# A graph network on one core: SyncE and ScalarE fetch some source-node rows one by one beside GpSimd's gathers

## The chip, the core and the metric

The kernel runs on one core of a Trainium2 chip. The metric is the device time of one execution, in microseconds (us). Three runs of the kernel before lay between 18106.76 and 18142.97 us, with a median of 18109.13 us. Engines are named as in the profile: PE (TensorE, with PEld for its weight loads), DVE (VectorE), ACT (ScalarE), POOL (GpSimd) and SP (SyncE). A "q" behind an engine's name means its sequencer: register instructions, waits and the issuing of DMAs.

## What is computed

A graph has N = 12,500 nodes with D = 32 float32 features and E = 200,000 directed edges, sorted by destination. Four layers follow one another, each with a normalization in front and the old features added behind. In each, every edge reads the row of features of its source node, and the sums over the edges of one destination are formed:

```
L0: neigh = segment_sum(h[src], dst) / max(count, 1);   relu([h, neigh] @ W + b)
L1: w_e = MLP(edge features), a 32 x 32 matrix per edge; six times:
    msg_e = out[src_e] @ w_e;  m = relu(segment_sum(msg, dst) + conv_bias);  out = GRU(m, out)
L2: (1 + eps) * h + segment_sum(relu(h[src] + edge features), dst)
L3: normalized sum over edges and self loops
```

So the edges are swept nine times: once for L0, six times for L1 and once each for L2 and L3.

## The kernel before

**Tiles and groups.** 128 edges make a tile (EDGES), one edge on each partition; ten tiles (GT) make a group. There are 1,563 tiles in G = 157 groups, the last with three tiles. A sweep is one call of dense_sweep(kind, feat_in, feat_out). Kind 0 is L0, kind 1 one of the six steps with the recurrence (GRU) of L1, kinds 2 and 3 are L2 and L3. The features lie in DRAM as a table of N rows of 128 bytes, written by the sweep before.

**The gather.** On POOL, lines 1071 to 1077, each tile has one indirect DMA: from feat_in it fetches 128 rows, with the indices in a column of src_idx, into tile j of buffer g % 4 of xe (which is xg for kinds 1 to 3, and a part of gb for kind 0). Each adds 16 to the semaphore e_ga[g % 4]. Ahead of group g, POOL waits on e_s1 until the sums of group g - 4 are through, so that the buffer is free: it can be some three groups ahead of the sums. Who needs a group waits for `gathered(g)`, the count for all groups so far in that buffer: DVE in spread (line 1102) and messages (line 1127), PE in outer (line 1268) and sums (line 1319).

**The rest of a step.** Each engine runs a loop over steps s that was unrolled in Python, with one group per step, and the engines meet by semaphores alone:

- Kind 1: DVE spreads the gathered rows into xm (line 1106), PE multiplies them with the hidden edge features (line 1265), ACT evacuates (line 1438), PE combines (line 1283), folds and chains, ACT evacuates sums into cp (line 1411).
- Kinds 0, 2, 3: DVE makes a membership matrix (line 1123), for kind 2 also the messages (lines 1129 and 1133); PE sums (line 1324) and carries the last sum on (line 1331); ACT evacuates into cp (line 1413). In kind 0 ACT also makes the hidden edge features, three relus (line 1421) and a store (line 1424); in kind 2 it copies edge features into a bank (line 1430).
- SP, in this order: it loads edge data for the next group (features: lines 1024, 1027 and 1030), then stores cp to DRAM (store: line 1036 loads the address into a register after waiting for cp, line 1037 issues the DMA), then, in about every sixth step, it loads a chunk of 500 nodes' sums (line 1053) and stores a chunk of new features (line 1063, in kind 3 line 1060).

**Around the sweeps.** Each ends with close: semaphores are cleared, and all engines meet at a barrier (line 139). Ahead of the first sweep, a block (lines 1528 to 1563) normalizes the input on DVE while SP loads two tables (srow, lines 1555 and 1557) and small weights (lines 1561 and 1562); then SP waits for the features and stores them to feat (store_whole, line 1520).

Of the kernel before, what the change touches and what calls it, by code (L numbers as in the profile page):

```python
# [22 lines left out]
GT = 10  # L23
# [11 lines left out]
CB = 4  # L35
CN = P * CB
PAD_DST = 1 << 20
WIN = 128
# [8 lines left out]
def bass_gnn(nc, x, srcg, src_t, dst_t, dst_rows, ef_e, ef_t, w0, b0, lin0, lin0_b, en1, en1_b,  # L47
# [3 lines left out]
    with ExitStack() as ctx:  # L51
# [910 lines left out]


        c_sum = sb("c_sum", [P, 2, CB, D + 2])
        c_agg = sb("c_agg", [P, 2, CB, D])
# [12 lines left out]

        def gathered(g):

            return 16 * sum(n_tiles(k) for k in range(g % 4, g + 1, 4))

# [3 lines left out]
        def dense_sweep(kind, feat_in, feat_out):  # L986
# [31 lines left out]
            with nc.Block() as block:  # L1018
                @block.sync
                def _(sp):  # L1020
# [19 lines left out]
                    for s in range(last_step + 1):  # L1040
                        if s + 1 < G:
                            features(s + 1, (s + 1) % 2)
                        if 0 <= s - lag < G:
                            store(s - lag)
                        c = chunk_at(s, -1)
                        if c is not None:
                            last = sums_for(c) - 1
                            sp.wait_ge(e_st[last % 2], 16 * (last // 2 + 1))
                            if kind < 2:
                                wait(sp, n_tr, n_turn * (c - 2) + 1)  # L1050
                            else:
                                wait(sp, n_pre, c - 1)
                            sp.dma_start(c_sum[:, c % 2, :, :] if kind == 0 else c_agg[:, c % 2, :, :],
                                         table[CN * c:CN * c + CN, :].rearrange("(p b) d -> p b d", p=P)
                                         ).then_inc(n_ld[c % 2], 16)
                        c = chunk_at(s, store_at)
                        if c is not None:
                            sp.wait_ge(n_hs, c + 1)
                            if kind == 3:
                                sp.dma_start(out[CN * c:CN * c + CN, :].rearrange("(p b) d -> p (b d)", p=P),  # L1060
                                             in_chunk(xcur, c).rearrange("p b d -> p (b d)")).then_inc(n_fs, 16)
                            else:
                                sp.dma_start(feat_out[CN * c:CN * c + CN, :].rearrange("(p b) d -> p (b d)", p=P),
                                             in_chunk(hcur, c).rearrange("p b d -> p (b d)")).then_inc(n_fs, 16)
# [4 lines left out]
                @block.gpsimd  # L1069
                def _(pool):  # L1070
                    for g in range(G):
                        wait(pool, e_s1, g - 3)
                        for j in range(n_tiles(g)):
                            t = GT * g + j
                            pool.indirect_dma_start(out=xe[:, g % 4, j, 0:D], out_offset=None, in_=feat_in[:, :],  # L1075
                                                    in_offset=bass.IndirectOffsetOnAxis(ap=src_idx[:, t:t + 1], axis=0)
                                                    ).then_inc(e_ga[g % 4], 16)
                    for r in range(4):
                        pool.wait_ge(e_ga[r], gathered(G - 4 + (r - G) % 4))  # L1079

                @block.vector
                def _(dve):
# [13 lines left out]
                    def spread(g):  # L1096
# [4 lines left out]
                                          ps[7][:, None, 0:W].to_broadcast([128, GT, W]), ALU.is_equal).then_inc(e_oh, 1)  # L1101
                        dve.wait_ge(e_ga[r], gathered(g))
                        for j in range(nt):
# [13 lines left out]
                    def messages(g):  # L1117
                        b, r, nt = g % 2, g % 4, n_tiles(g)
                        wait(dve, e_s1, g - 1)
                        if kind == 0:  # L1120
                            dve.tensor_copy(xe[:, r, :, D:D + 1].rearrange("p j o -> p (j o)"),
# [4 lines left out]
                        if kind == 2:  # L1126
                            dve.wait_ge(e_ga[r], gathered(g))
                            dve.wait_ge(e_hr, g + 1)
# [123 lines left out]
                def _(pe):  # L1252
# [4 lines left out]
                    def outer(g):  # L1257
# [9 lines left out]
                        wait(pe, e_sx, g)  # L1267
                        pe.wait_ge(e_ga[r], gathered(g))
                        for j in range(0, nt, 4):
# [46 lines left out]
                    def sums(g):  # L1316
                        b, r = g % 2, g % 4
                        pe.wait_ge(e_mat, g + 1)
                        pe.wait_ge(e_ga[r], gathered(g))
                        if kind == 2:  # L1320
# [82 lines left out]
                def _(act):  # L1403
# [84 lines left out]
                    for s in range(last_step + 1):  # L1488
                        if s < G:
# [4 lines left out]
                            if kind == 2:  # L1494
                                edges_to_psum(s)
                        if kind == 1 and 0 <= s - 1 < G:
                            g = s - 1
# [15 lines left out]
                    if kind == 0:  # L1513
                        for b in range(2):
                            act.wait_ge(e_hs[b], 16 * len(range(b, G, 2)))
            close((*edge_sems, *chunk_sems), e_ga)

# [7 lines left out]
        with nc.If(is_dense > 0):  # L1525
            nc.all_engine_barrier()
            srow = sb("srow", [128, 2, SL])
            with nc.Block() as block:
# [25 lines left out]
                def _(sp):  # L1554
                    sp.dma_start(srow[:, 0, :], slotnode0[0:1, 0:128 * SL].rearrange("o (g a) -> (o g) a", a=SL)
                                 ).then_inc(m_ra, 16)
                    sp.dma_start(srow[0:G - 128, 1, :], slotnode0[0:1, 128 * SL:G * SL].rearrange("o (g a) -> (o g) a", a=SL)
                                 ).then_inc(m_ra, 16)
                    sp.wait_ge(e_w1, 2)
                    for j in range(2):  # L1560
# [290 lines left out]
```

## Time and profile before

| What | Value |
|---|---|
| median of 3 runs | 18109.13 us (18106.76 to 18142.97) |
| the profiled execution, its own time | 18106.61 us |
| its span, first to last instruction | 18105.1 us |
| instructions in the span | 293742 |
| mean granted TensorE clock | 0.838 of full speed |
| busy: PE, DVE, ACT, POOL | 74%, 40%, 35%, 73% |
| DMA packets, bytes | 926392, 1085.22 MB |

Times in the rows are us from the start of the span unless marked ns. The idle time in brackets or behind a bar is that of the engine just before the instruction, and behind the arrow stands what ended it. "issue" means that the engine waited for nothing that the profile shows. The span and the time of the profiled execution differ by 1.5 us.

### The profile page before, as it was taken

To read this page: it belongs to the slowest core of one execution; us is meant where nothing else is said; L and a number is where in the kernel's file an instruction comes from. 1 tells how busy PE (TensorE), PEld (TensorE's weight loads), DVE (VectorE), ACT (ScalarE), POOL (GpSimd) and SP (SyncE) were. 2 spreads that over 40 slices of the span, in tenths; PEclk is the share of its full clock that TensorE was granted. 3 is DMA by queue.
4 is the path that set the end of the run, shared out by engine and by line. 5 is a ranking of instruction groups with operands and counts; after the bars stand their busy time and mean duration, and the time that the engine had idled before them with its cause. 6 is when DMAs were issued, how large, how long until landed. Compare 5 with 4: busy or idle time off the path is not lost. (4 is left out here: it accounts for less than half of the span.)

```text
span 18105.1 us, 293742 instructions
## 1 busy us (share of the span) xinstructions
PE 13363.7 (74%) x105838; PEld 9699.6 (54%) x105838; DVE 7286.3 (40%) x14618; ACT 6261.3 (35%) x17806; POOL 13289.3 (73%) x14083
## 2 busy tenths in 40 slices
PE   4777788888888888888888888888888333333333
PEld 4666566565565565655566565556566333333333
DVE  2111255554555455545555455545555222211111
ACT  0111245454454454444455445444455100000000
POOL 5777777776777677767777677767777677777777
PEclk9999999998999899989999899989999555555555
DMA  2333222222222222222222222222222111111111
GB/s 73 83 83 82 75 70 71 68 71 64 71 70 70 65 70 70 70 66 69 70 70 71 64 70 70 69 65 69 70 71 70 33 30 30 30 24 17 16 17 16
DMA packets 926392, 1085.22 MB, mean 60 GB/s; under 512 B 457883, under 2 KB 773734, under 8 KB 924966
## 3 DMA queue, kind: packets, MB, share of 16 engines
q1 hardware_dynamic: 452214, 731.96, 12.9%
q0 software_dynamic: 450144, 231.37, 9.6%
q10 hardware_dynamic: 22608, 102.90, 1.4%
q8 instruction: 892, 14.61, 0.3%
q14 instruction: 534, 4.37, 0.1%
HBM read 919.56 MB, written 145.58 MB: 59 GB/s over the span
## 5 line engine op out<-in xcount | busy, mean ns | idle before, releaser
L1075 POOL DMA_INDIRECT xg<-feat,src_idx x12504 | 11811.5, 945 | 4167.5 <-issue 3870.7
L1265 PE MATMUL bank<-xm,ehg 128*128 128x384 f32 x18756 | 7063.1, 537 | 1498.0 <-DVE xm L1106 1496.9
L1106 DVE SCALAR_TENSOR_TENSOR xm<-bank,rank_t,xg 128x384 f32<-128x384 f32 x9378 | 5425.6, 614 | 3134.6 <-DMA xg<-feat,src_idx 1911.3
L1265 PEld LDWEIGHTS bank<-xm,ehg 128*128 128x128 f32 x18756 | 3856.5, 210 | 4232.9 <-issue 1245.6
L1438 ACT ACTIVATE gb<-bank 128x384 f32<-128x384 f32 x9378 | 4602.3, 492 | 3373.7 <-PE bank L1265 3316.4
L1324 PE MATMUL bank<-xg,gb 128*128 128x32 f32 x6252 | 1390.0, 401 | 2529.0 <-DVE xg L1133 1282.7
L1324 PEld LDWEIGHTS bank<-xg,gb 128*128 128x128 f32 x6252 | 1356.9, 331 | 2576.0 <-issue 2218.7
L1075 POOL DMA_INDIRECT gb<-feat,src_idx x1563 | 1475.2, 944 | 563.9 <-issue 475.7
L1283 PE MATMUL bank<-gb,w 128*32 128x120 f32 x60288 | 1744.7, 268 | 7.8 <-ACT tp L1455 7.8
L1413 ACT ACTIVATE cp<-bank 128x32 f32<-128x32 f32 (+1 forms) x471 | 93.5, 198 | 4488.3 <-PE bank L1331 4473.2
L1446 ACT ACTIVATE sx<-bank 32x36 f32<-32x36 f32 (+1 forms) x3768 | 704.3, 187 | 2536.7 <-PE bank L1294 2503.0
L1283 PEld LDWEIGHTS bank<-gb,w 128*32 128x32 f32 x60288 | 1503.9, 110 | 58.8 <-issue 31.9
L1123 DVE TENSOR_TENSOR gb<-bank,dstrel_t 128x1280 f32<-128x1280 f32 x471 | 695.3, 1482 | 1030.9 <-PE bank L1324 1030.8
L1324 PE MATMUL bank<-gb 128*128 128x34 f32 x3126 | 696.2, 406 | 460.2 <-issue 372.6
L1324 PEld LDWEIGHTS bank<-gb 128*128 128x128 f32 x3126 | 678.8, 331 | 568.6 <-issue 475.7
L1271 PEld LDWEIGHTS bank<-onehot,xg 128*128 128x128 f32 (+1 forms) x5628 | 746.1, 172 | 300.0
L1311 PE MATMUL bank<-en_bd,eft 65*128 65x256 f32 x1570 | 727.7, 650 | 41.0 <-DMA eft<-in_ef_t 41.0
L1271 PE MATMUL bank<-onehot,xg 128*128 128x48 f32 (+1 forms) x5628 | 718.9, 247 | 0.0
L1311 PEld LDWEIGHTS bank<-en_bd,eft 65*128 65x128 f32 x1570 | 501.4, 331 | 172.4 <-issue 41.1
L1129 DVE TENSOR_TENSOR xg<-xg,bank 128x320 f32<-128x320 f32 (+1 forms) x157 | 76.1, 485 | 1181.8 <-DMA xg<-feat,src_idx 1177.8
L1421 ACT ACTIVATE ehg<-bank 128x512 f32<-128x512 f32 (+1 forms) x471 | 213.8, 526 | 706.2 <-PE bank L1311 706.2
L1191 DVE TENSOR_TENSOR c_rz<-bank,bias_ih 125x256 f32<-125x256 f32 x150 | 63.7, 425 | 848.6 <-PE bank L1366 848.6
(176 smaller groups left out, 5453.7 us busy)
## 6 DMA issues: line engine op xcount, KB each, us to landing
ehg<-ehid SPq DMA_DIRECT2D x942, 640.0 KB
xg<-feat,src_idx POOLq DMA_INDIRECT x12504
ehid<-ehg ACTq DMA_DIRECT2D x157, 640.0 KB, 3.0
eft<-in_ef_t SPq DMA_DIRECT2D x157, 160.0 KB, 3.1
ehg<-in_ef_e SPq DMA_DIRECT2D x157, 160.0 KB
gb<-feat,src_idx POOLq DMA_INDIRECT x1563
nodesum<-cp SPq DMA_DIRECT2D x1256, 16.0 KB
feat<-hcur SPq DMA_DIRECT2D x200, 62.5 KB
```

Of the source, the lines that this page charges most:

```text
L1075: pool.indirect_dma_start(out=xe[:, g % 4, j, 0:D], out_offset=None, in_=feat_in[:, :], in_offset=bass.IndirectOffsetOnAxis(ap=src_idx[:, ...
L1106: dve.scalar_tensor_tensor(xm[:, t % 4, :].rearrange("p (i w) -> p i w", w=W), ps[7][:, None, 0:W].to_broadcast([128, D, W]), rank_t[:, t: ...
L1123: dve.tensor_tensor(member[:, b, :, :], ps[7][:, None, 0:WIN].to_broadcast([128, GT, WIN]), dstrel_t[:, GT * g:GT * g + GT, None].to_broad ...
L1265: pe.matmul(ps[t % 3][:, 0:D * W], lhsT=ehg[:, b, KF * j:KF * j + KF], rhs=xm[:, t % 4, :], start=True, stop=True).then_inc(e_pt, 1)
L1271: last = pe.matmul(ps[4][0:D * k, W * j:W * (j + k)], lhsT=xg[:, r, j:j + k, :].rearrange("p j d -> p (j d)"), rhs=onehot[:, b, W * j:W * ...
L1283: last = pe.matmul(ps[5][D * c:D * c + D, 0:SL], lhsT=w2[:, k + c, :], rhs=gb[:, b, k + c, :], start=(k == 0), stop=(k == D - 4))
L1311: last = pe.matmul(ps[q // 2][:, 2 * KF * (q % 2):2 * KF * (q % 2) + 2 * KF], lhsT=eft[:, b, EDGES * q:EDGES * q + EDGES], rhs=en1_bd[:, : ...
L1324: last = pe.matmul(ps[4 + 2 * b][:, 0:DW], lhsT=member[:, b, j, :], rhs=xe[:, r, j, :], start=(j == 0), stop=(j == n_tiles(g) - 1))
L1413: act.activation(cp[:, b, 0:DW], ps[4 + 2 * b][:, 0:DW], ACT.Copy).then_inc(e_cp, 1)
L1421: last = act.activation(ehg[:, b, 4 * KF * q:4 * KF * q + k], ps[q][:, 0:k], ACT.Relu)
L1438: act.activation(gb[:, b, :, W * j:W * j + W], ps[t % 3][:, 0:D * W].rearrange("p (i w) -> p i w", w=W), ACT.Copy).then_inc(e_g, 1)
L1446: last = act.activation(cols(sx4[rows, b, :]), cols(ps[4][rows, 0:SL]), ACT.Copy)
```

## The change

In every eighth group, from group 8 to group 152 (19 groups a sweep), POOL leaves out the gather of the last tile, and in kinds 0, 2 and 3 that of the last two. These tiles' rows are fetched one row per DMA: in each step of the eight before such a group SP issues 16 row DMAs (gather_rows with q = 0), and in kinds 0, 2 and 3 ACT issues 16 for the second tile (q = 1). In kind 1 ACT issues none. Sixteen node indices at a time are loaded into registers from a new table row_idx. The rows land in rows_in, from which DVE copies a tile of them into the place in xe where the gather would have put it (rows_to_group). DVE and PE wait for that copy (rows_there) besides the gathers. Before the first sweep, SP fills row_idx with two DMAs from the table src_t of indices, read across its rows, and waits for them.

```diff
+ROW_PERIOD = 8
+ROWS_A_STEP = 16
...
+        n_row_tiles = (G - 2) // ROW_PERIOD
+        row_idx = sb("row_idx", [n_row_tiles, 2, EDGES], i32)
+        rows_in = sb("rows_in", [EDGES, 2, 4, D])
...
-        def gathered(g):
-
-            return 16 * sum(n_tiles(k) for k in range(g % 4, g + 1, 4))
+        def row_tile(g):
+
+            k = g // ROW_PERIOD - 1
+            return k if g % ROW_PERIOD == 0 and 0 <= k < n_row_tiles else None
+
+        def n_row_queues(kind):
+            return 1 if kind == 1 else 2
+
+        def n_gathers(g, kind):
+
+            return n_tiles(g) - (n_row_queues(kind) if row_tile(g) is not None else 0)
+
+        def gathered(g, kind):
+
+            return 16 * sum(n_gathers(k, kind) for k in range(g % 4, g + 1, 4))
+
+        def gather_rows(eng, q, kind, s, feat_in):
+
+            k, part = divmod(s, ROW_PERIOD)
+            first = ROWS_A_STEP * part
+            if q >= n_row_queues(kind) or k >= n_row_tiles or first >= EDGES:
+                return
+            if part == 0:
+                wait(eng, r_cp[q], k - 3)
+            for e in range(first, min(first + ROWS_A_STEP, EDGES), 16):
+                _, nodes = nc.values_load_multi_w_load_instructions(
+                    row_idx[k:k + 1, q, e:e + 16], engines=(eng.engine,), min_val=0, max_val=N - 1,
+                    skip_runtime_bounds_check_because="the transfer checks its own bounds")
+                for i in range(16):
+                    eng.dma_start(rows_in[e + i:e + i + 1, q, k % 4, :], feat_in[bass.ds(nodes[i], 1), :]
+                                  ).then_inc(r_ld[q][k % 4], 16)
+
+        def rows_to_group(dve, g, kind, t):
+
+            k = row_tile(g)
+            if k is not None:
+                for q in range(n_row_queues(kind)):
+                    dve.wait_ge(r_ld[q][k % 4], 16 * EDGES * (k // 4 + 1))
+                    dve.tensor_copy(t[:, g % 4, GT - 1 - q, 0:D], rows_in[:, q, k % 4, :]).then_inc(r_cp[q], 1)
+
+        def rows_there(eng, g, kind):
+            k = row_tile(g)
+            if k is not None:
+                for q in range(n_row_queues(kind)):
+                    eng.wait_ge(r_cp[q], k + 1)
...
                         if s + 1 < G:
                             features(s + 1, (s + 1) % 2)
+                        gather_rows(sp, 0, kind, s, feat_in)
                         if 0 <= s - lag < G:
                             store(s - lag)
...
-                        for j in range(n_tiles(g)):
+                        for j in range(n_gathers(g, kind)):
...
-                        dve.wait_ge(e_ga[r], gathered(g))
+                        rows_to_group(dve, g, kind, xg)
+                        rows_there(dve, g, kind)
+                        dve.wait_ge(e_ga[r], gathered(g, kind))
...
                         wait(dve, e_s1, g - 1)
+                        rows_to_group(dve, g, kind, xe)
...
-                        pe.wait_ge(e_ga[r], gathered(g))
+                        rows_there(pe, g, kind)
+                        pe.wait_ge(e_ga[r], gathered(g, kind))
...
                             if kind == 2:
                                 edges_to_psum(s)
+                        gather_rows(act, 1, kind, s, feat_in)
...
-            close((*edge_sems, *chunk_sems), e_ga)
+            close((*edge_sems, *chunk_sems, *row_sems), e_ga)
...
+                    with nc.allow_non_contiguous_dma(reason="one transposed index table"):
+                        for q in range(2):
+                            first = GT * ROW_PERIOD + GT - 1 - q
+                            sp.dma_start(row_idx[:, q, :],
+                                         src_t.rearrange("p t -> t p")[first:first + GT * ROW_PERIOD * (n_row_tiles - 1) + 1:
+                                                                       GT * ROW_PERIOD, :]).then_inc(r_ix, 16)
+                    sp.wait_ge(r_ix, 32)
                     sp.wait_ge(e_w1, 2)
```

## Rows read from the trace of the kernel before

**Rows 1.** The page's parts 1 and 2: busy time, and the clock by slices.

```profile
PE 13363.7 (74%) x105838; PEld 9699.6 (54%) x105838; DVE 7286.3 (40%) x14618; ACT 6261.3 (35%) x17806; POOL 13289.3 (73%) x14083
...
PEclk9999999998999899989999899989999555555555
```

**Rows 2.** POOL in order of time: the ends of sweeps one and two (start, duration).

```profile
2104.53 0.94 POOL L1075 DMA_INDIRECT gb<-feat,src_idx  x1 [0.30 <-issue]
2136.06 0.94 POOL L1075 DMA_INDIRECT xg<-feat,src_idx  x1 [30.59 <-POOLq L139]
...
4087.27 0.94 POOL L1075 DMA_INDIRECT xg<-feat,src_idx  x1 [0.30 <-DMA xg<-feat,src_idx]
4132.47 0.94 POOL L1075 DMA_INDIRECT xg<-feat,src_idx  x1 [44.26 <-POOLq L139]
```

**Rows 3.** All gathers, line 1075: durations in ns (min/median/max), first and last start.

```profile
L1075 POOL DMA_INDIRECT xg<-feat,src_idx x12504: 938/944/2244, 2136.1 to 18083.5; - x199
L1075 POOL DMA_INDIRECT gb<-feat,src_idx x1563: 940/944/1295, 154.2 to 2104.5; - x196
```

**Rows 4.** Busy time of each engine in three sweeps (kinds 0, 1, 2), clock, DMA share, GB/s.

```profile
154.20:2105.50 1951.30, 1488.66 (x5186) 1222.85 (x5186) 324.22 (x708) 261.84 (x715) 1475.24 (x1563) 1.00 0.30 82
2136.00:4088.20 1952.20, 1712.04 (x15337) 1162.98 (x15337) 1015.82 (x2048) 968.08 (x2719) 1476.14 (x1563) 0.93 0.27 70
...
14157.90:16110.40 1952.50, 720.22 (x3414) 687.15 (x3415) 419.14 (x734) 87.02 (x334) 1476.28 (x1563) 0.50 0.16 30
```

**Rows 5.** Two steps of kind 1 in order of time, DVE and SP among all engines.

```profile
6007.66 5.63 DVE L1106 SCALAR_TENSOR_TENSOR xm<-bank,rank_t,xg 128x384 f32<-128x384 f32 x10 [4.81 <-DMA xg<-feat,src_idx]
...
6010.08 0.34 SPq L1027 DMA_DIRECT2D ehg<-ehid  x1
...
6020.13 5.63 DVE L1106 SCALAR_TENSOR_TENSOR xm<-bank,rank_t,xg 128x384 f32<-128x384 f32 x10 [6.39 <-DMA xg<-feat,src_idx]
...
6021.11 0.35 SPq L1037 DMA_DIRECT2D nodesum<-cp  x1
```

**Rows 6.** SP's store, lines 1036 and 1037: durations in ns (min/median/max).

```profile
L1036 SPq TENSOR_LOAD <-gbase_i x1413: 262/271/1009, 186.8 to 18091.7; - x177
L1036 SPq FUSED_REGOPS  x1413: 147/152/164, 187.3 to 18092.1; - x177
...
L1037 SPq FUSED_REGOPS  x1413: 37/37/48, 187.5 to 18092.4; - x177
L1037 SPq MOVE nodesum<-cp x1413: 29/29/42, 187.6 to 18092.5; - x177
L1037 SPq DMA_DIRECT2D nodesum<-cp x1413: 332/344/405, 187.7 to 18092.5; - x177
```

**Rows 7.** The block ahead of the first sweep in order of time: SP, and PE after srow.

```profile
112.51 0.32 SPq L1557 DMA_DIRECT2D srow<-slotnode  x1
...
114.91 0.47 PE L1550 MATMUL bank<-ident,srow 128*120 128x128 f32 x1 [57.54 <-DMA srow<-slotnode]
...
115.69 0.28 SPq L1562 DMA_DIRECT2D en_bd<-in_en_b  x1
116.01 0.31 SPq L1561 DMA_DIRECT2D en_bd<-in_en  x1
...
136.52 0.28 SPq L1520 DMA_DIRECT2D feat<-hcur  x1
```

**Rows 8.** DMA queues (packets, MB, share of 16 engines), and SP's wait for the store of 3,125 rows.

```profile
q1 hardware_dynamic: 452214, 731.96, 12.9%
q0 software_dynamic: 450144, 231.37, 9.6%
...
SPq L1528 <- DMA feat<-hcur: 15.9, 1, 15.9
```

**Rows 9.** Kind 0: ACT in one step, and DVE's SBUF-to-SBUF copies of line 1121 by form.

```profile
1001.88 1.36 ACT L1421 ACTIVATE ehg<-bank 128x512 f32<-128x512 f32 x3 [4.21 <-PE bank L1311]
...
L1121 DVE COPY gb<-w_t 128x10 f32<-128x10 f32 x157 | 29.8, 190 | 179.4 <-PE bank L1324 179.4
```

More of the change, by code:

```diff
@@ L960, in store_features @@
             sp.wait_ge(m_st, 16 + n)
+        n_row_tiles = (G - 2) // ROW_PERIOD
+        row_idx = sb("row_idx", [n_row_tiles, 2, EDGES], i32)
+        rows_in = sb("rows_in", [EDGES, 2, 4, D])
+        r_ld = [[sem(f"rows_in{q}{k}") for k in range(4)] for q in range(2)]
+        r_cp = [sem(f"rows_copied{q}") for q in range(2)]
+        r_ix = sem("row_indices_in")
+        row_sems = (*r_ld[0], *r_ld[1], *r_cp)
         c_sum = sb("c_sum", [P, 2, CB, D + 2])
@@ L1078, in _ @@
                     for r in range(4):
-                        pool.wait_ge(e_ga[r], gathered(G - 4 + (r - G) % 4))
+                        pool.wait_ge(e_ga[r], gathered(G - 4 + (r - G) % 4, kind))
                 @block.vector
@@ L1126, in messages @@
                         if kind == 2:
-                            dve.wait_ge(e_ga[r], gathered(g))
+                            rows_there(dve, g, kind)
+                            dve.wait_ge(e_ga[r], gathered(g, kind))
                             dve.wait_ge(e_hr, g + 1)
@@ L1318, in sums @@
                         pe.wait_ge(e_mat, g + 1)
-                        pe.wait_ge(e_ga[r], gathered(g))
+                        rows_there(pe, g, kind)
+                        pe.wait_ge(e_ga[r], gathered(g, kind))
                         if kind == 2:
```

## The prediction

> **What bounds the kernel now.** The page's busy shares come first [rows 1]: PE 74%, POOL 73%, nothing near 100%, so the shares alone don't tell. The order of time on POOL does [rows 2]. A gather starts, lasts 0.94 us, 0.30 us pass, and the next starts. The last gather of sweep one starts at 2104.53 us, the first of sweep two at 2136.06 and its last, the 1,563rd, at 4087.27: 1951.2 us for 1,562 distances, 1.249 us each. A gather lasts 0.94 us in the median in both groups of them [rows 3], and the sweeps of the three kinds shown take 1951.3, 1952.2 and 1952.5 us from first to last gather [rows 4], though PE is busy 1489, 1712 and 720 us in them and its clock is granted in full, at 0.93 and at 0.50. So POOL never waits for anybody inside a sweep: the nine sweeps are 9 x 1,562 x 1.249 = 17,558 us of the span of 18,105, and the rest is the start, the barriers and the tails. The consumers wait for it: DVE stands idle 4.81 and 6.39 us for the gather ahead of a group of kind 1 [rows 5]. A gather left out is thus worth its whole distance, 1.249 us, as long as nobody else needs more time than POOL.
>
> **What is removed.** G = 157 gives (157 - 2) // 8 = 19 groups with fetched rows. Six sweeps of kind 1 lose 19 gathers each, three others 38 each: 6 x 19 + 3 x 38 = 228 gathers, 228 x 1.249 = **284.8 us**. POOL's mean pace falls from 12.49 us a group to (1,563 - 19) x 1.249 / 157 = 12.28 in kind 1 and (1,563 - 38) x 1.249 / 157 = 12.13 in the others. These are the times that each engine's step must now stay under.
>
> **What SP gets.** In 152 steps of each sweep: one load of 16 indices and 16 row DMAs, placed between features and store. The nearest rows for a row DMA are SP's own store with a register address [rows 6]: FUSED_REGOPS 0.037, MOVE 0.029, the DMA. The DMA of a single row (line 1562) takes 0.28 us, and the next instruction starts 0.04 us after its end [rows 7]. With three gaps of 0.04: 0.037 + 0.029 + 0.28 + 0.12 = 0.47 us a row, 7.5 us for sixteen. Bounds: 0.32 without register work (5.1 us in all), 0.53 with the 0.344 us of the larger store (8.5). No trace shows a load of 16 registers. One register takes 0.27 us [rows 6]; from below one such load with its gap, 0.3, from above sixteen, 16 x 0.31 = 5.0. The code asks for 16 neighbouring words of one partition in one call, so I take one load plus 15 times what a MOVE with its gap may cost (0.04), 0.9 us. SP's own step is the store's five instructions and asserts with gaps, some 1.2 us, and features, 0.34 to 0.43: 1.6. Sum: 7.5 + 0.9 + 1.6 = **10.0 us**, under 12.13 and 12.28.
>
> What is queued behind the rows on SP is the store of cp, then chunk loads and stores. In kind 1, features went out at 6010.08 and the next store at 6021.11, when ACT had made cp [rows 5]; SP only waited in between. Rows from 6010.5 to 6018.9 end before. The last sixteen land some 2 us after issue (srow: issued 112.51, used 114.91 [rows 7]), near 6021, and DVE wanted to go on at 6020.13, or 1.2 us earlier since a gather is gone. So every eighth group DVE may be late by 1 to 2 us. PE was busy 1712 us of 1952 in such a sweep [rows 4], 10.9 us a group, so some 1.3 us come back in each group after that, and POOL runs up to three groups ahead: nobody makes it wait. I put this at zero; uncovered, it would cost 6 x 19 x 2 = 228 us.
>
> **What ACT gets** in kinds 0, 2 and 3: the same 8.4 us. Its fullest step is that of kind 0: relus 1.36 us [rows 9], a store of about 0.34 as on SP, the copy to cp 0.2, gaps 0.3. 8.4 + 2.2 = 10.6 us, under 12.13. PE's carry and SP's store wait for that copy to cp; it came after the sums of the same step anyway, so it isn't later while 10.6 fits.
>
> **DVE's copies**, 228 of 0.19 us (line 1121, 128 partitions from SBUF to SBUF [rows 9]), fall into its idle time: zero. Do they hold POOL up? In sweep one 157 such copies ran beside the gathers, whose median is the same 944 ns as without them [rows 3]: zero again. The Trainium skill (SBUF — State Buffer, section "SBUF: two separate sides") says the opposite of such copies: a float32 copy within SBUF on VectorE locks GpSimd out of the port by which it writes descriptors. By that rule up to 228 x 0.19 = 43 us would come off the gain; the trace does not agree.
>
> **The index table, ahead of sweep one.** Two transfers read 19 x 128 words of 4 bytes each, none next to another: 4,864 pieces. SP issues them after line 1557 at 112.8 and now waits for them before the small loads and the store of feat, which went out at 136.52 [rows 7]; that cover is 23 us. What is behind SP's wait: that store, the barrier, all of sweep one. No row shows 4-byte pieces. From below, the 3,125 rows of feat took 15.9 us [rows 8], 5.1 ns each: 25 us. The gathers' queue is nearer, since its rows are small and scattered too: 9.6% of 16 x 18,105 us over 14,067 x 128 rows is 15.4 ns of one DMA engine for a row; if the pieces don't spread over engines, 4,864 x 15.4 = 75 us. From above, q1's mean packet, 12.9% of 16 x 18,105 us / 452,214 = 83 ns: 404 us. I take 75: nineteen partitions divide badly among 16 engines, and size and scatter are those of the gathered row. From 115 (after srow has landed) to 190, then 2.5 us for the end and the small loads, so the store goes out at 192.5 instead of 136.5: **+56 us** (+6 with the lower bound, +385 with the upper).
>
> **Sum**, against the profiled execution's 18,106.6 us: 18,106.6 - 284.8 + 56 = 17,878, say **17,880**. That execution lies 2.5 us under the median of the runs; I leave that. A measurement of this kernel can tell some 0.2% (36 us) from no change.
>
> **Rivals.**
>
> *SP's queue becomes the bound* (slower). If the 16 indices cost sixteen loads, 5.0 us, SP's step is 7.5 + 5.0 + 1.6 = 14.1 us. A sweep then takes 152 x 14.1 + 5 x 12.4 = 2205 us, 254 more than now, nine times: 18,106.6 + 2,286 + 56 = 20,450. It decides from a step of 12.39 us on, where the sweeps' gain just pays for the table. For it: the one load seen costs 0.27. Against: one call for neighbouring words. Chance 0.14.
>
> *The load grows with its indices, but less*: each costs two thirds of a single load with its gap (0.31), 0.2 us, 3.2 in all. SP's step is 12.3, a sweep 152 x 12.3 + 62 = 1932 (19 less), ACT's in kind 0 is 12.9, that sweep 2023 (72 more): 18,106.6 - 8 x 19 + 72 + 56 = 18,083, no change. That is between one load and sixteen, and no row speaks for it. Chance 0.07. The Trainium skill (Runtime: NRT & Kernel Launch, section "Instruction fetch mechanics") gives about 200 ns a register even in bulk, for loads from HBM; ours come from SBUF, and the trace has only single ones.
>
> *The table is dear*: 83 ns a piece, +385: 18,106.6 - 284.8 + 385 = 18,207. Against: that mean is of packets mostly far larger. Chance 0.06.
>
> *PE takes over in kind 1*, and the 114 gathers there give nothing: 18,106.6 - 142.4 + 56 = 18,020. For it: 1712 of 1952 us busy, and a clock of 0.93 [rows 4]. Against: DVE's idle 4.8 and 6.4 us in each group. Chance 0.03.
>
> **How the numbers follow.** The forecast has 0.70. Its own range is 17,828 (table at 5.1 ns) to some 17,950 (table at 30 ns). With the rivals at 18,020 and 18,083 it makes 0.80, so the range is 17,820 to 18,090; the two dearer ones are left out. Faster by over 0.2%: 0.70 + 0.03, and parts of the load's and the table's cases (0.04): 0.77. Within 0.2%: 0.05. Slower: 0.14, and the rest of the table's case: 0.18.
>
> **What would show it.** Line 1075 has 12,314 + 1,525 = 13,839 gathers, still 1.249 us apart, with nothing but issue between them; a sweep of kind 1 lasts 1927 us from first to last gather, one of the others 1904. SP's row DMAs last 0.28 us at a distance of 0.47, the load of 16 indices about 0.9. The first gather starts near 210 us instead of 154. It is wrong if POOL's gathers show waits of microseconds for PE (then a consumer is late: look at DVE's wait for the rows, and at SP's or ACT's steps of over 12.1 us), or if the first gather is far from 210.

## The result and the profile of the changed kernel

The changed kernel takes **17,913.0 us**, the median of 4 runs (17,898.6 to 17,928.2), against 18,108.4 us for the kernel before: a ratio of 0.9888, 95% interval 0.9871 to 0.9905, or 195 us less. The profiled execution is the longest of the four: 17,928.2 us, with a span of 17,926.3.

The busy times and the clock (the page's parts 1 and 2, answering [rows 1]): POOL has 228 instructions less, DVE as many more. No share tells of a new bound.

```profile
PE 13312.1 (74%) x105838; PEld 9694.1 (54%) x105838; DVE 7341.6 (41%) x14846; ACT 6239.6 (35%) x17806; POOL 13103.3 (73%) x13855
```

The gathers, now line 1127 (durations in ns, min/median/max, first and last start; answering [rows 3]), and POOL in order of time where sweeps one and two end (answering [rows 2]):

```profile
L1127 POOL DMA_INDIRECT xg<-feat,src_idx x12314: 941/947/2227, 2142.7 to 17905.2; - x199
L1127 POOL DMA_INDIRECT gb<-feat,src_idx x1525: 941/947/1297, 162.4 to 2088.4; - x191
```

```profile
162.44 1.30 POOL L1127 DMA_INDIRECT gb<-feat,src_idx  x1 [96.28 <-POOLq L141]
...
2088.42 0.94 POOL L1127 DMA_INDIRECT gb<-feat,src_idx  x1 [0.30 <-issue]
2142.67 0.95 POOL L1127 DMA_INDIRECT xg<-feat,src_idx  x1 [53.30 <-POOLq L141]
...
4073.90 0.95 POOL L1127 DMA_INDIRECT xg<-feat,src_idx  x1 [0.30 <-issue]
4121.57 0.94 POOL L1127 DMA_INDIRECT xg<-feat,src_idx  x1 [46.72 <-issue]
```

12,314 + 1,525 = 13,839 gathers, as counted. The first starts at 162.44 us; before, it was 154.2 [rows 3]. Sweep two takes 4073.90 - 2142.67 = 1931.2 us for 1,543 distances, 1.252 each. Sweep one does not fit: 1926.0 us for 1,524 distances are 1.264 each, and the tail behind it, from the last gather to the next sweep's first, is 54.3 us, where it was 31.5 [rows 2].

The same three sweeps by windows (PE, PEld, DVE, ACT, POOL busy, clock, DMA share, GB/s; answering [rows 4]):

```profile
162.40:2089.40 1927.00, 1459.48 (x5113) 1210.63 (x5113) 323.75 (x736) 246.20 (x703) 1443.12 (x1525) 1.00 0.30 82
2142.70:4074.90 1932.20, 1700.80 (x15332) 1157.44 (x15332) 1022.55 (x2066) 965.18 (x2716) 1461.41 (x1544) 0.93 0.27 71
14066.30:15974.80 1908.50, 720.40 (x3415) 687.33 (x3415) 424.74 (x771) 87.00 (x334) 1443.18 (x1525) 0.50 0.16 31
```

The first and the third window have the same 1,525 gathers, but the first, kind 0, is 18.5 us longer. Here is where to look.

What SP and ACT issue (answering [rows 6]): the loads of 16 indices on line 1013, the row DMAs on line 1017.

```profile
L1013 SPq TENSOR_LOAD <-row_idx x1368: 972/1003/3085, 162.9 to 17850.3; - x196
L1013 ACTq TENSOR_LOAD <-row_idx x456: 1181/1206/3332, 171.3 to 17848.7; - x152
```

```profile
L1017 SPq FUSED_REGOPS  x21888: 37/37/52, 164.3 to 17857.9; - x199
L1017 SPq MOVE rows_in<-feat x21888: 29/29/42, 164.4 to 17858.0; - x199
L1017 SPq DMA_DIRECT2D rows_in<-feat x21888: 224/228/804, 164.5 to 17858.0; - x199
...
L1017 ACTq DMA_DIRECT2D rows_in<-feat x7296: 222/223/545, 173.4 to 17856.3; - x198
```

One step of SP in kind 1 shows sixteen of them at once, between features of one group and of the next (in order of time; answering SP's rows of [rows 5]), and the waits of DVE (kinds 1 to 3 together) and of SP's queue show what stays idle:

```profile
6149.67 0.36 SPq L1078 DMA_DIRECT2D ehg<-ehid  x1
6151.41 6.44 SPq L1017 DMA_DIRECT2D rows_in<-feat  x16
```

```profile
DVE xg L1026 <- DMA rows_in<-feat: 668.1, 106, 22.9
```

```profile
SPq L1087 <- ACT cp L1469: 2578.6, 848, 13.7
```

6.44 / 16 = 0.40 us a row. SP still waits for cp 2578.6 us in the 6 x 157 = 942 steps of kind 1, 2.7 us a step of 12.3: by that it is busy some 9.5 us a step.

The block ahead of the first sweep (SP in order of time, and SP's wait on line 1627; answering [rows 7]):

```profile
112.27 15.56 SPq L1621 DMA_DIRECT2D row_idx<-in_src_t  x2
143.31 0.33 SPq L1627 DMA_DIRECT2D en_bd<-in_en  x1
...
144.66 0.29 SPq L1579 DMA_DIRECT2D feat<-hcur  x1
```

```profile
SPq L1627 <- DMA row_idx<-in_src_t: 15.4, 1, 15.4
```

The table takes from 112.27 to 143.31, of which 15.56 us are its two issues and 15.4 the wait; the store of feat goes out at 144.66 instead of 136.52 [rows 7], 8.1 us later.

### The profile page after: what moved, and what is told of

Same layout as the page of the kernel before. It is cut to its first block and busy times, and to the rows that moved or that the text cites. A ratio compares the mean times of both kernels' runs of the same rounds, so it can differ in the third digit from the quotient of the medians.

```text
span 17926.3 us, 383264 instructions
## 1 busy us (share of the span) xinstructions
PE 13312.1 (74%) x105838; PEld 9694.1 (54%) x105838; DVE 7341.6 (41%) x14846; ACT 6239.6 (35%) x17806; POOL 13103.3 (73%) x13855
## 5 line engine op out<-in xcount | busy, mean ns | idle before, releaser
L1127 POOL DMA_INDIRECT xg<-feat,src_idx x12314 | 11657.6, 947 | 4159.2 <-issue 3978.6
L1340 PEld LDWEIGHTS bank<-gb,w 128*32 128x32 f32 x60288 | 1508.3, 110 | 58.0 <-issue 31.1
L1259 DVE TENSOR_TENSOR c_hn<-c_rz,c_hn 125x128 f32<-125x128 f32 x150 | 44.2, 295 | 886.0 <-ACT c_rz L1540 886.0
```

The costliest lines, as they stand in the source:

```text
L1340: last = pe.matmul(ps[5][D * c:D * c + D, 0:SL], lhsT=w2[:, k + c, :], rhs=gb[:, b, k + c, :], start=(k == 0), stop=(k == D - 4))
```

## Kind 0, step by step

The waits of sweep one in the changed kernel (162 to 2089 us; engine, line, releaser, us in total, times, longest), and one chunk step of it in order of time:

```profile
ACT cp L1471 <- issue: 808.2, 82, 10.5
...
PE bank L1382 <- DVE gb L1178: 320.4, 57, 10.8
...
POOL gb L1127 <- PE bank L1382: 22.2, 12, 3.8
```

```profile
1379.10 6.39 ACTq L1017 DMA_DIRECT2D rows_in<-feat  x16
...
1382.10 0.27 PE L1389 MATMUL bank<-cp,gsel 128*1 128x34 f32 x2
...
1385.59 0.20 ACT L1471 ACTIVATE cp<-bank 128x34 f32<-128x34 f32 x1 [9.92 <-issue]
...
1387.22 0.32 SPq L1105 DMA_DIRECT2D c_sum<-nodesum  x1
...
1390.76 0.17 DVE L1210 TENSOR_SCALAR dis<-c_sum 125x4 f32<-125x4 f32 x1 [13.69 <-DMA c_sum<-nodesum]
...
1393.52 4.48 PE L1382 MATMUL bank<-gb 128*128 128x34 f32 x20 [6.58 <-DVE gb L1178]
...
1398.28 0.95 POOL L1127 DMA_INDIRECT gb<-feat,src_idx  x1 [1.94 <-PE bank L1382]
```

"issue" ahead of an ACT instruction is here ACT's own sequencer, busy with row DMAs. PE's carry is done at 1382.37, and the copy to cp could follow at once; but it stands behind ACT's row DMAs in the code and starts when they are out, 3.2 us later. SP's store and, behind it, the load of a chunk's sums go out after cp. DVE stands 13.69 us for that chunk and makes the next groups' membership only afterwards; PE stands 6.58 us for the membership; and by then POOL's four buffers are full, so a gather waits 1.94 us. Twelve such waits add up to 22.2 us in the sweep. The group that closes the sweep would be late as well, which would be the longer tail; the experiments test both.

## The experiments

This is the state of every kernel, from the first and last start of the gathers of each sweep in its trace (us; "tails of kind 1" is the sum of the six):

```
kernel             first  kind 0  tail 0  kind 1   tails of   kind 2  kind 3  runs:
                   gather                 (six)    kind 1                     median
before             154.2  1950.3   31.5   11708.5  313.6      1951.3  1952.2  18108.4
changed            162.4  1926.0   54.2   11588.5  335.1      1907.5  1909.4  17913.0
f_as_changed       162.7  1926.1   54.1   11565.2  344.7      1903.4  1905.2  17906.5
c_no_rows          162.3  1903.1   32.3   11565.3  327.8      1903.7  1905.2  17850.7
d_rows_extra       163.0  1951.3   31.3   11708.2  328.7      1951.2  1952.6  18131.1
a_act_after        162.4  1903.8   31.7   11564.3  342.6      2165.4  1905.5  18136.5
b_kind0_sp         162.2  1926.9   32.1   11565.4  340.3      1903.2  1905.3  17884.1
e_act_by_kind      162.3  1903.6   31.7   11563.7  349.3      1903.8  1905.0  17857.8
g_period7          153.5  1963.9   61.3   11544.1  352.9      1897.4  1898.0  17917.9
h_period6          153.9  2079.6   43.9   12192.1  464.7      2004.8  1923.7  18910.7
j_wait_later       161.1  1904.1   32.1   11564.4  345.6      1903.8  1905.4  17864.5
i_period7_kind0_sp 154.7  1923.6   32.4   11541.8  356.1      1895.9  1897.9  17860.6
k_table_split      153.4  1904.5   31.5   11570.3  345.4      1904.4  1906.3  17858.5
```

**f_as_changed** is the changed kernel once more, as it stands.

> The changed kernel itself once more. The distance of the gathers was 1.252 us in its profile and 1.249 in four kernels with as many or more row DMAs. If that belongs to one execution or one loading of the program, it will be 1.249 here, and the sum 17,913 - 30 = 17,885 or so; if it belongs to this program, 1.252 again and 17,913. In both cases the stalls of kind 0 and its tail of 54 us stay.

17,906.5 us, ratio 0.9885 (0.987 to 0.990). Its gathers are 1.249 us apart (11565.2 / 6 / 1,543), and sweep one with its long tail is the same to 0.1 us. So the 1.252 belongs to the one profiled execution above, and the loss in kind 0 to the kernel. The total was missed by 21 us: the 30 us had been taken off the median, but only that execution, the longest of its four, is shown to have had them. The terms below are therefore taken from f_as_changed.

**c_no_rows** leaves the row DMAs and the waits for them out. DVE sets rows_in to zero once, ahead of the first sweep, and copies those zeros, so that the sums lack these edges. All else stays:

```diff
         def gather_rows(eng, q, kind, s, feat_in):
 
+            return
...
-                    dve.wait_ge(r_ld[q][k % 4], 16 * EDGES * (k // 4 + 1))
```

> The same gathers are left out, but no row is fetched; DVE copies a tile of zeros in their place (the sums lack these edges). Theory (the row DMAs make every gather 2 to 3 ns longer): gathers at 1.249 us, no stalls, 18,108 - 285 + 8 = 17,832. Rival (layout or program, not traffic): 1.252 us, 41 us more, 17,873. If the distance differs from execution to execution whatever the kernel, the runs of one kernel will spread by some 30 us here too.

17,850.7 us, ratio 0.9858 (0.9843 to 0.9873). Kind 0 is 1903.1 and its tail 32.3: with no row DMAs there are no stalls. The sweeps of kinds 1 to 3 (kind 1 as the sum of six) are the same to 0.3 us with and without rows, so the row DMAs of SP and ACT cost nothing inside them. The theory that they make every gather 2 to 3 ns longer falls with that. The tails of kind 1 are 16.9 us shorter than in f_as_changed, but still 14.2 longer than before, and they are most of the 19 us by which the time lies over the expected 17,832.

**d_rows_extra** fetches the rows and lets POOL gather them as well; DVE copies them to a place that nobody reads:

```diff
-            return n_tiles(g) - (n_row_queues(kind) if row_tile(g) is not None else 0)
+            return n_tiles(g)
...
-                    dve.tensor_copy(t[:, g % 4, GT - 1 - q, 0:D], rows_in[:, q, k % 4, :]).then_inc(r_cp[q], 1)
+                    dve.tensor_copy(rows_sink[:, 2 * (k % 2) + q, :], rows_in[:, q, k % 4, :]).then_inc(r_cp[q], 1)
```

> All 14,067 gathers stay, the rows are fetched as well, and DVE copies them to a tile that nobody reads: the cost of the fetch alone. If it is hidden but for the table: 18,108 + 8 = 18,116, gathers at 1.249 us. If the row DMAs make every gather 3 ns longer: 42 us more, 18,158. If ACT's rows slow the sweep of kind 0: its lag grows by up to 0.3 us a group and its tail is longer than 31.5 us by 10 to 25 us.

18,131.1 us, ratio 1.0012 (1.0003 to 1.0021). Every sweep is as long as before, to 1.0 us: 29,184 more DMAs and 228 more copies on DVE do not lengthen a gather. Its span is 23.9 us over that of before: the first gather is 8.8 us later, and the tails of kind 1 are 15.1 longer. The expected 18,116 lacked the tails. Kind 0's tail is 31.3: with POOL at its old pace of 12.49 us a group, ACT keeps up even with the copy behind the rows.

**b_kind0_sp** lets ACT fetch nothing in kind 0, so that POOL leaves out one gather instead of two there:

```diff
-            return 1 if kind == 1 else 2
+            return 1 if kind < 2 else 2
```

> Kind 0 without ACT's rows: there POOL gathers these 19 tiles again; SP's rows stay. Theory (ACT's rows): the sweep of kind 0 runs at POOL's distance with 1,544 gathers, 1,928 to 1,933 us, tail 31 to 33 us, lag of cp behind the group's last gather constant near 20 us; in all some 16 us less than the changed kernel, 17,897. Rival (SP's rows or the consumers alone): the lag still grows along the sweep, the tail stays over 45 us, 17,913 or more.

17,884.1 us, ratio 0.9877 (0.9862 to 0.9892). Kind 0 takes 1926.9 us for its 1,544 gathers, 1.249 each, the tail is 32.1, and no gather waits. SP's rows are all there, so it was ACT's rows that cost the 45 us. POOL is slower here too, at 12.28 us a group instead of 12.13; the next two kernels leave its pace alone and only move the rows.

**a_act_after** moves ACT's rows behind its copy to cp, in all kinds:

```diff
+                    gather_rows(act, 1, kind, 0, feat_in)
                     for s in range(last_step + 1):
...
-                        gather_rows(act, 1, kind, s, feat_in)
...
                         node_functions(s)
+                        gather_rows(act, 1, kind, s + 1, feat_in)
```

> ACT fetches one step ahead, behind its copy of the sums to cp instead of ahead of it. Theory (ACT's rows hold up cp, and with it SP's store, the chunk load, DVE and PE, so that the sweep of kind 0 is no longer bound by POOL): no gather of kind 0 waits for PE any more, its 1,525 gathers take 1,904 to 1,909 us from first to last instead of 1,926, the tail behind them 31 to 33 us instead of 54; in all about 45 us less than the changed kernel, 17,870. Rival (SP's rows ahead of its store, or PE and DVE by themselves, limit that sweep): the stalls and the tail stay, 17,913.

18,136.5 us, ratio 1.0016 (1.0007 to 1.0025). Kind 0 is as the theory has it, 1903.8 with a tail of 31.7. The total was missed, since kind 2 takes 2165.4 us, for a reason that neither theory had (the waits of the whole kernel):

```profile
DVE xg L1185 <- ACT bank L1488: 1356.2, 153, 12.1
...
ACT bank L1488 <- issue: 1164.5, 152, 31.5
```

In kind 2, ACT opens a step with a copy of edge features for that same step (line 1488), and DVE's add waits for it, 8.9 us each time. Placed at the end of the step before, the rows stand ahead of it. There is one good place in kinds 0 and 3 and another in kind 2.

**e_act_by_kind** takes both:

```diff
+                    if kind != 2:
+                        gather_rows(act, 1, kind, 0, feat_in)
                     for s in range(last_step + 1):
...
-                        gather_rows(act, 1, kind, s, feat_in)
+                        if kind == 2:
+                            gather_rows(act, 1, kind, s, feat_in)
...
                         node_functions(s)
+                        if kind != 2:
+                            gather_rows(act, 1, kind, s + 1, feat_in)
```

> ACT fetches one step ahead and behind its copy to cp in kinds 0 and 3, and where the change has it (behind the copy of edge features, ahead of cp) in kind 2. Theory: kind 0 loses its stalls as in a_act_after (1,904 us and a tail of 32), and kind 2 is back at 1,904 to 1,908 us with a tail of 22, since DVE's add no longer waits for a copy that stands behind rows: 17,850 to 17,870. Rival (something else made kind 2 slow in a_act_after): kind 2 stays near 2,165 us, 18,136.

17,857.8 us, ratio 0.9858 (0.9842 to 0.9873): better than the kernel before and the changed one, 49 us under f_as_changed, and 7 us from c_no_rows. Kind 0 is 22.5 us shorter and its tail 22.4: 44.9 of the 49. The waits of sweep one (162 to 2066 us):

```profile
ACT ehg L1479 <- issue: 1175.3, 150, 8.9
...
PE bank L1382 <- DVE gb L1178: 71.3, 23, 4.7
```

Now it is the relus that stand behind the row DMAs (1175.3 us of "issue"), and no longer cp. PE waits 71.3 us for the membership instead of 320.4, and no gather waits for PE.

**g_period7** and **h_period6** ask how much more the queues can carry: a tile in every 7th or 6th group, with ACT placed as above, SP's and ACT's steps at 20 and 24 rows and two loads, and the wait for the table behind the store of feat. In h_period6 ACT fetches none in kind 0.

```diff
-ROW_PERIOD = 8
-ROWS_A_STEP = 16
+ROW_PERIOD = 7
+ROWS_A_STEP = 20
...
-                    sp.wait_ge(r_ix, 32)
                     sp.wait_ge(e_w1, 2)
...
                     store_whole(sp, feat, 1)
+                    sp.wait_ge(r_ix, 32)
```

> e_act_by_kind with a fetched tile in every seventh group (22 instead of 19 a sweep), 20 rows a step, and SP's wait for the index table moved behind the store of feat. 36 gathers fewer, 45 us, and up to 8 us at the start: 17,800 to 17,820, if the steps fit: SP 20 x 0.41 + 1.5 + 1.6 = 11.3 us, ACT in kind 0 20 x 0.41 + 1.7 + 2.2 = 12.1 against POOL's pace there of 12.08. Rival (ACT's step, with its chunk work, is over the pace): gathers of kind 0 wait for PE or its tail grows, by 10 to 60 us.

17,917.9 us, ratio 0.9893 (0.9878 to 0.9908): the rival's outcome. Kinds 1 to 3 are shorter, as hoped, but kind 0 takes 1963.9 us with a tail of 61.3. PE waits there for ACT's relus, as it would if ACT's step is over POOL's pace, and 46 gathers wait for PE, 81.4 us in all:

```profile
PE bank L1370 <- ACT ehg L1481: 425.7, 119, 4.9
...
POOL gb L1129 <- PE bank L1384: 81.4, 46, 6.2
```

> The same with every sixth group (25 a sweep), 24 rows in five steps and 8 in the sixth, and no rows by ACT in kind 0: 275 gathers left out in all. SP's step is 24 x 0.41 + 1.6 + 1.6 = 13.0 us in five of six and 12.0 in the mean, against POOL's 12.04 to 12.24. If the mean decides: 17,790 to 17,800. If SP's longer steps or the chunk steps decide, SP is the bound: 0.1 us a step over the pace costs 16 us a sweep, 140 in all, and POOL's gathers show waits for PE in kind 1 and 2: over 17,900.

18,910.7 us, ratio 1.0443 (1.0428 to 1.0457). This is the outcome of the prediction's slower rival, SP's queue as the bound, here through more rows a step and not through sixteen loads: six sweeps of kind 1 take 12,192 us, 2032 each. In one such sweep (2260 to 4260 us) SP's steps with 24 rows take 14.2 us in the median and those with 8 rows 6.1, so 12.9 in the mean, where 12.0 was expected and POOL needs 12.24. SP hardly waits for cp any more:

```profile
SPq L1089 <- ACT cp L1471: 62.2, 37, 4.7
```

**j_wait_later** is e_act_by_kind with the wait for the table behind the store of feat, as in the diff above.

> The kernel with ACT's rows placed by kind, and SP's wait for the two index transfers moved behind the store of feat; nothing else. Theory (the index table's only price is the delay of that store: first gather at 162.3 us instead of 154.2): the first gather comes back to 153 to 154 us, and the time falls by as much as it comes earlier, 17,858 - 8.5 = about 17,849 us. Rival (the two transfers also keep the queue of the store of feat busy, so the store lands later whatever SP waits for): the first gather stays at 160 us or later and the time within 3 us of 17,858.

17,864.5 us, ratio 0.9864 (0.9847 to 0.9880); the first gather starts at 161.1, as the rival has it. The time is 6.5 us over its 17,858, where it allowed 3; the runs can't tell so little. Without the wait, the next small load takes its place (SP in order of time):

```profile
112.28 15.53 SPq L1626 DMA_DIRECT2D row_idx<-in_src_t  x2
127.85 14.44 SPq L1631 DMA_DIRECT2D en_bd<-in_en  x1
```

So it is not the wait that holds SP, but the queue behind those two transfers. In g_period7, with 22 rows of indices instead of 19, the same move had brought the first gather to 153.5.

**i_period7_kind0_sp** is g_period7 with no rows of ACT in kind 0:

```diff
-            return 1 if kind == 1 else 2
+            return 1 if kind < 2 else 2
```

> Period 7 (22 groups with fetched rows a sweep, SP 20 rows a step), and ACT fetches none in kind 0: 22 x 7 + 44 x 2 = 242 gathers left out instead of 228, table wait behind the store of feat. Theory (the period of 7 failed only by ACT's step in kind 0): the sweep of kind 0 has 1,541 gathers and takes 1,540 x 1.249 = 1923.5 us with a tail near 32, no gather waits for PE, the other sweeps stay at 1897 to 1924; total 17,858 - 14 x 1.249 - 8.7 = about 17,832 us. Rival (SP's longer step, 20 rows and two loads, delays the last transfers of a sweep or the store ahead of the chunk loads, and the tails of the sweeps of kind 1 grow to 54 to 56 us as one did with the period of 7): 17,845 to 17,860 us, no better than the period of 8.

17,860.6 us, ratio 0.9862 (0.9845 to 0.9878): the rival's outcome again. The sweeps are as the theory has them, and kind 0 ends as it should, but three tails of kind 1 grow to 54 to 57 us. There PE is late: in the third, its last product with the spread rows ends 24.5 us after the last gather's start (7992.10), against 12.2 in the kernel before (PE in order of time):

```profile
8014.35 2.20 PE L1323 MATMUL bank<-xm,ehg 128*128 128x384 f32 x6
```

That it is SP's longer step that makes PE late is not shown. Against e_act_by_kind, the profiled executions have 24 us less in the sweeps and the start and 7 more in the tails of kind 1; the medians lie 3 us apart the other way, so no gain is shown.

**k_table_split** is e_act_by_kind with each transfer of the index table cut in two; the wait stays where the change put it:

```diff
+                            for lo, hi in ((0, 16), (16, n_row_tiles)):
+                                at = first + GT * ROW_PERIOD * lo
+                                sp.dma_start(row_idx[lo:hi, q, :],
...
-                    sp.wait_ge(r_ix, 32)
+                    sp.wait_ge(r_ix, 64)
```

> The kernel with ACT's rows placed by kind, and each of the two index transfers of 19 rows cut into one of 16 rows and one of 3; the wait stays where the change put it. Theory (a transfer whose 19 rows can't be dealt out evenly runs on about one DMA engine, as the DMA share of 0.09 from 116 to 143 us shows, while the 22 rows of the period of 7 kept most engines busy and went out in 2.7 us): the four transfers are issued within 4 us instead of 15.3, the store of feat goes out at 136 to 138 us, as soon as the features are there, the first gather starts at 154 to 155 us, and the time is about 17,858 - 8 = 17,850 us. Rival (the 22 rows were fast for another reason, such as their distance in the source table, and the number of rows doesn't matter): the issue still takes 12 us or more, and the first gather stays at 160 to 162.5 us.

The table is there after 7.7 us instead of 31 (SP in order of time), and the first gather starts at 153.4 us:

```profile
112.03 4.44 SPq L1628 DMA_DIRECT2D row_idx<-in_src_t  x4
119.70 0.32 SPq L1634 DMA_DIRECT2D en_bd<-in_en  x1
```

The issue took 4.4 us where "within 4" was expected. The time, 17,858.5 us, ratio 0.9857 (0.9841 to 0.9874), is that of e_act_by_kind: the 9 us are shown by the trace, and are less than the runs can tell. The share of the 16 DMA engines while the table runs (windows; the last three columns are clock, DMA share and GB/s) is one engine's in the changed kernel, and seven to eleven engines' with other numbers of rows:

```profile
118.00:143.00 25.00, 0.00 (x0) 0.00 (x0) 17.52 (x11) 0.38 (x1) 0.00 (x0) 1.00 0.09 1
```

```profile
113.00:119.00 6.00, 0.70 (x2) 0.35 (x2) 5.59 (x6) 0.00 (x0) 0.00 (x0) 1.00 0.48 6
```

```profile
114.00:119.00 5.00, 0.70 (x2) 0.34 (x2) 4.59 (x4) 0.00 (x0) 0.00 (x0) 1.00 0.66 12
```

These are the changed kernel (19 rows), k_table_split (16 and 3) and i_period7_kind0_sp (22): 0.09, 0.48 and 0.66 of 16 engines are 1.4, 7.7 and 10.6. The Trainium skill (DMA: Bandwidth & Descriptors, section "Why a DMA increments its semaphore by 16 and not by 1") says that a DMA uses the largest number of engines up to 16 that divides the size of the slowest dimension above 1 on both of its sides. That gives 1 for 19 rows, 16 and 3 for the cut ones, 11 for 22; the trace agrees for 19 and 22, and the 7.7 of the cut ones lies between 3 and 16.

## Why the prediction was right, and where not

The forecast was 229 us less, and 195 came. In f_as_changed's trace the span is 200.8 us under that of before: 284.8 for the gathers left out, less 22.5 of stalls in kind 0 (1926.1 against e_act_by_kind's 1903.6), 22.6 for its tail, 31.1 for the tails of kind 1 and 8.5 for the first gather, with 0.7 back elsewhere. Both signs by which the prediction said it would be wrong showed: gathers of kind 0 waited for PE, up to 3.8 us, and the first gather started at 162 us, not near 210.

- **POOL sets the pace, and a gather is worth 1.249 us**: right. 228 were left out, and where nobody held POOL up (kinds 1 to 3, and kind 0 in c_no_rows), the sweeps shortened by 1.24 to 1.26 us for each.
- **SP's step of 10.0 us fits**: right, some 9.5. The load of 16 indices took 1.0 us (0.9 forecast), a row 0.40 to 0.41 (0.47). h_period6 shows the rival's mechanism where the step doesn't fit. The Trainium skill (Runtime: NRT & Kernel Launch, section "Instruction fetch mechanics") gives about 200 ns a register, by which the load would be an estimated 3.2 us; here 16 neighbouring indices from SBUF took 1.003, 63 ns each.
- **"PE's carry and SP's store wait for that copy to cp; it came after the sums of the same step anyway, so it isn't later while 10.6 fits"**: this step failed. ACT's share of work fitted, its order did not: cp stood behind sixteen row DMAs, and every sixth step it has a chain of SP, DVE and PE behind it. It cost 22.5 us of stalls and 22.6 of tail; b_kind0_sp takes away ACT's rows and e_act_by_kind moves them, and each takes both away.
- **DVE late by 1 to 2 us each eighth group costs nothing in kind 1**: right inside the sweeps. In the six of kind 1 DVE waited for rows at 77 of 114 copies, 4.4 us on average (337.7 us; the 106 waits shown above hold kinds 2 and 3 as well), where it otherwise waits for gathers, and c_no_rows has the same six sweeps to 0.1 us in all. By how much DVE itself was late is not shown.
- **DVE's copies hold nobody up**: right, by d_rows_extra and f_as_changed. The reason given for it was weak, as the median over 1,563 gathers would not move for 157 longer ones; the sweeps do show it. In d_rows_extra, with all gathers, the six sweeps of kind 1 hold 114 of the 228 copies and take 11,708.2 us against 11,708.5 before. The rule of the Trainium skill (SBUF — State Buffer, section "SBUF: two separate sides"), by which up to 43 us were at stake, does not show in these traces.
- **The index table, +56 us**: mis-sized, +8.5 measured. The pieces did stay on about one engine, as supposed, but 4,864 of them took 31 us, 6.4 ns each instead of 15.4: nearer the lower bound of 5.1, from the store of feat. The gathers' queue was the wrong row to take.
- **The tails**: a term that the sum lacked. Six tails of kind 1 are 31.1 us longer in f_as_changed, and 21.5 in the changed kernel's first profile. They grow in two parts (PE in order of time in the first such tail: its last product with the spread rows, and two runs of the 64 matmuls of the combine):

```profile
4098.04 2.20 PE L1265 MATMUL bank<-xm,ehg 128*128 128x384 f32 x6
...
4103.14 1.85 PE L1283 MATMUL bank<-gb,w 128*32 128x120 f32 x64
...
4107.20 1.85 PE L1283 MATMUL bank<-gb,w 128*32 128x120 f32 x64 [1.31 <-ACT tp L1455]
```

```profile
4037.99 2.20 PE L1321 MATMUL bank<-xm,ehg 128*128 128x384 f32 x6
...
4043.05 2.58 PE L1340 MATMUL bank<-gb,w 128*32 128x120 f32 x64
...
4048.24 3.43 PE L1340 MATMUL bank<-gb,w 128*32 128x120 f32 x64 [1.05 <-ACT tp L1513]
```

The first is the kernel before, the second e_act_by_kind. The last product starts 10.8 us after the sweep's last gather (4087.27 [rows 2]) before and 12.8 after it (4025.21) in e_act_by_kind: PE is 2.0 us later. Then the two runs, the same work, take 3.70 and 6.01 us, which is PE's clock. In both kernels PE has just stood 2.4 us for a chunk of sums; in e_act_by_kind the granted clock is 0.68 over the first run and 0.50 over the second (1.2 of 2.4 GHz), in the kernel before 1.00 over both, and it falls later in the tail. The mean granted clock of the tail is 0.85 before and 0.71 in e_act_by_kind. Over the six tails of f_as_changed, 14.5 of the 31.1 us arise before the end of PE's last product and 16.6 behind it. Why PE is later and why its clock falls earlier is open: d_rows_extra, with every gather, has 15 us more in these tails, c_no_rows, with no row, 14, and the kernels with both changes and a period of eight 22 to 36.

The misses partly cancel: 45 us of kind 0 and 31 of tails were lost, 48 were saved on the table, and that leaves 28. That the time came so near was luck in part. With the table at its measured 8.5 us, the same sum would have been about 17,830, some 76 us under f_as_changed.

## What to carry to other kernels

When work is given to an engine that has time, its free time per step is only half of the question; the other half is what stands behind the new work in that engine's order, and who waits for it. Find the longest chain that starts there (here cp, store, chunk load, DVE, PE, and so POOL's buffers), and put the new work behind its start; the best place can differ by stage. A small transposed transfer is priced by how many DMA engines share it: look at the DMA share while it runs, and cut it so that its rows divide well (16 and 3 in place of 19 here).

## What the runs showed of the hardware

- A load of 16 neighbouring indices from SBUF into registers took 1.00 us on SP and 1.21 on ACT, where one register took 0.27.
- Two transfers of 2,432 pieces of 4 bytes held the issuing queue for 15.3 to 15.6 us, and without a wait the next small load behind them another 14.4; with 22 rows the two took 2.7 us, with 25 rows 4.9.
- 29,184 single-row DMAs from two other queues left the distance of POOL's gathers at 1.249 us.
- One execution of the changed kernel had its gathers 1.252 us apart, 0.24% more, and another 1.249; the runs don't tell why.
